# Two-layer conditioned linear attention on one core: where eps, offset and variance are computed, z in its own SBUF pair, and the loads of x

**Profiler page.** The page is one execution under the profiler, slowest core; times in us unless marked ns, Lnnn a source line. Parts: engine busy times, 40 slices in busy tenths (PEclk is TensorE's granted clock), DMA queues, the critical chain, the costliest instruction groups (busy, mean ns, idle before and its releaser), DMA issues.

```text
span 324.9 us, 8984 instructions
## 1 busy us (share of the span) xinstructions
PE 275.3 (85%) x2778; PEld 198.2 (61%) x2778; DVE 276.8 (85%) x872; ACT 216.2 (67%) x495; POOL 250.6 (77%) x268
## 2 busy tenths in 40 slices
PE   2459950989999999999999999799999999986443
PEld 1247630767877666666666777577777767766221
DVE  3653813899999999999999999999999999998721
ACT  1330770597567787777778888788888889874210
POOL 2200100499979999999999999899999999999990
PEclk9955995899899999999999999999999999999758
DMA  6890496287446557476576465466767667845737
GB/s 220 264 270 16 40 251 183 55 248 122 99 103 124 111 89 143 88 126 126 105 100 135 84 133 129 100 101 157 121 101 131 114 99 164 196 100 117 176 80 243
DMA packets 90990, 43.59 MB, mean 134 GB/s; under 512 B 71936, under 2 KB 85056, under 8 KB 90944
## 3 DMA queue, kind: packets, MB, share of 16 engines
q1 hardware_dynamic: 84048, 34.90, 54.0%
q10 hardware_dynamic: 6896, 8.13, 7.9%
HBM read 21.94 MB, written 4.29 MB: 81 GB/s over the span
## 4 chain that ended last, share of the span: by engine, by line
PE 40%; DVE 24%; issue 15%; DMA 11%; ACT 4%; POOL 3%; ACTq 1%; DVEq 1%; SPq 0%; POOLq 0%
PE ps_qv L1154 13%; DMA x_all<-in_x 7%; PE ps_k L1134 7%; PE ps_eo L1191 6%; PE ps_y L1251 4%; DVE y_stats L928 3%; DVE ps_zg L955 3%; PE ps_y L1103 3%; DVE y_n L917 3%; DVE x_stats L767 2%; DVE x_all L972 2%; DVE q_max L853 2%; PE ps_eq L1206 2%; PE ps_eq L1225 2%; PE ps_eo L1172 2%
## 5 line engine op out<-in xcount | busy, mean ns | idle before, releaser
L580 POOL TENSOR_SCALAR y_z<-y_n,y_mv,y_rstd 128x256 f32<-128x256 f32 x64 | 77.6, 1219 | 3.4
L1154 PE MATMUL ps_qv<-w_hi,zt_hi 128*128 128x512 f16 x128 | 49.4, 386 | 3.4 <-DVE q_sub L863 1.8
L1251 PE MATMUL ps_y<-att_e,eq_t 128*128 128x132 f32 (+1 forms) x256 | 37.5, 292 | 14.0 <-DVE att_e L882 10.7
L1154 PE MATMUL ps_qv<-w_hi,zt_lo 128*128 128x512 f16 x128 | 49.3, 385 | 0.0
L1154 PE MATMUL ps_qv<-w_lo,zt_hi 128*128 128x512 f16 x128 | 49.2, 385 | 0.0
L1251 PEld LDWEIGHTS ps_y<-att_e,eq_t 128*128 128x128 f32 x256 | 34.1, 199 | 23.2 <-issue 21.7
L389 ACT ACTIVATE ps_zg<-x_all,x_shift,x_rstd 128x256 f32<-128x256 f32 x64 | 33.7, 559 | 17.8 <-DVE x_shift L797 17.5
L546 POOL TENSOR_TENSOR x_rstd<-x_ve,neg_half 128x2 f32<-128x2 f32 x32 | 22.8, 712 | 28.9 <-ACT ps_zg L389 16.7
L1191 PE MATMUL ps_eo<-wo_hi,gt_hi 128*128 128x256 f16 x128 | 36.4, 284 | 10.2 <-DVE x_all L972 9.1
L1134 PE MATMUL ps_k<-zt_hi,w_hi 128*128 128x256 f16 x128 | 35.4, 277 | 8.9 <-DMA zt_lo<-z_lo 7.8
L595 POOL TENSOR_TENSOR h_half<-y_z,film_ab 128x512 f32<-128x512 f32 x32 | 40.7, 1271 | 1.5
(11 more groups left out here) (87 smaller groups left out, 699.5 us busy)
## 6 DMA issues: line engine op xcount, KB each, us to landing
film_ab<-film_rows SPq DMA_DIRECT2D x32, 256.0 KB, 3.7
m_row<-mask_rows SPq DMA_DIRECT2D x32, 128.0 KB, 3.9
out<-x_all SPq DMA_DIRECT2D x16, 256.0 KB, 3.2
x_all<-in_x ACTq DMA_DIRECT2D x1, 2560.0 KB, 13.6
wemb<-in_w_emb ACTq DMA_DIRECT2D x2, 1024.0 KB, 6.1
x_all<-in_x ACTq DMA_DIRECT2D x1, 1024.0 KB, 8.6
w_raw<-in_w_in SPq DMA_DIRECT2D x1, 768.0 KB, 4.8
w_raw<-in_w_in ACTq DMA_DIRECT2D x1, 768.0 KB, 5.7
```

The source lines that it names most:

```text
L580: last = pool.tensor_scalar(part(y_z[p], t), part(y_n[p], t), y_mv[p][:, 2 * t:2 * t + 1], y_rstd[p][:, t:t + 1], ALU.subtract, ALU.mult)
L1154: last = mm(part(ps_qv, t, BANK), zz[p][:, (t * C + c) * P:(t * C + c + 1) * P], w[l][:, c * W + D:(c + 1) * W], start=(n == 0), stop=(n = ...
L1251: last = mm(ps_y[:, t * BANK + c * E:t * BANK + (c + 1) * E], eq_t[p][:, c * S + t * P:c * S + (t + 1) * P], part(att_e[l][p], c, E), star ...
```

**Starting point.**

| | us |
|---|---|
| median of three runs | 328.49 |
| the three runs | 324.43, 328.49, 328.51 |
| the profiled execution | 327.58 |
| its span on the core | 324.9 |
| PE, DVE, ACT, POOL busy | 275.3, 276.8, 216.2, 250.6 |

**Task.**

```python
xn = _ln(x, ln_w, ln_b)
q = softmax((xn @ Wq + bq).reshape(b, t, h, dh), axis=-1)     # over a head's features
k = softmax((xn @ Wk + bk).reshape(b, t, h, dh), axis=1)      # over the tokens
v = (xn @ Wv + bv).reshape(b, t, h, dh)
att = einsum('bnhd,bnhl->bhdl', k, v)
y = einsum('bnhd,bhdl->bnhl', q, att).reshape(b, t, d)
scale, shift = split(silu(emb) @ W_emb + b_emb, 2)            # per sequence
hh = _ln(y, ln2_w, ln2_b) * (1.0 + scale) + shift
return x + silu(hh) @ W_out + b_out
```

**Patch.**

- y's eps: `y_mv` has three columns per tile, the third set to EPS once, and y_variance is a sum (TENSOR_REDUCE) over variance and EPS in place of a TENSOR_SCALAR.
- y's mean: a new DVE operation y_offset makes y_shift = -mean * rstd; normalise_y is now y_n * rstd + shift and waits for y_shift.
- x_variance moves from DVE to POOL.
- z has an SBUF pair of its own, which x_normalise writes and z_high and z_low read; the bank, now `ps_g`, holds the gate only, and the waits between the two are gone.
- The load of sequences 6 to 15 becomes two: 6 to 9 at step 0 and 10 to 15 at step 2 of later_loads.
- The order of operations in every `step(s)` and all lags are new.

```diff
-        ps_zg = bank("ps_zg")
+        ps_g = bank("ps_g")
...
                 if s == 0:
                     load_chunked(wo_raw[0], w_out[0], C, w_late_in[0])
                     load_chunked(wemb[0], w_emb[0], EC, w_late_in[0])
+                    load_sequences(6, 4, x_in[3])
...
-                if s == 3:
-                    load_sequences(6, B - 6, x_in[3])
+                if s == 2:
+                    load_sequences(10, B - 10, x_in[4])
...
-            def x_normalise(a, bank_before):
+            def x_normalise(a):
...
-                if bank_before.exists:
-                    act.wait_ge(g_lo_ready, bank_before.index + 1)
-                elif j > 0:
-                    act.wait_ge(z_lo_ready, j)
+                if not a.first_two:
+                    act.wait_ge(z_lo_ready, j - 1)
                 for t in range(T):
-                    last = nc.scalar.activation(part(ps_zg, t), part(sequence_of(a), t), ACT.Identity,
+                    last = nc.scalar.activation(part(z[p], t), part(sequence_of(a), t), ACT.Identity,
...
+            def x_variance(a):
+                j, p = a.index, a.parity
+                pool.wait_ge(x_stats_ready, j + 1)
+                if not a.first_two:
+                    pool.wait_ge(x_rstd_ready, j - 1)
+                pool.tensor_scalar(x_ve[p][:, :], x_mv[p][:, 1:2 * T:2], Z_SCALE ** -2, EPS * Z_SCALE ** -2, ALU.mult, ALU.add)
...
             def normalise_y(a):
-                pool.wait_ge(y_rstd_ready, j + 1)
+                pool.wait_ge(y_shift_ready, j + 1)
...
-                    last = pool.tensor_scalar(part(y_z[p], t), part(y_n[p], t), y_mv[p][:, 2 * t:2 * t + 1],
-                                              y_rstd[p][:, t:t + 1], ALU.subtract, ALU.mult)
+                    last = pool.tensor_scalar(part(y_z[p], t), part(y_n[p], t), y_rstd[p][:, t:t + 1],
+                                              y_shift[p][:, t:t + 1], ALU.mult, ALU.add)
...
-                vec.scalar_tensor_tensor(z_lo[p][:, :], ps_zg[:, :], Z_SCALE, z_hi[p][:, :], ALU.add, ALU.subtract)
+                vec.scalar_tensor_tensor(z_lo[p][:, :], z[p][:, :], Z_SCALE, z_hi[p][:, :], ALU.add, ALU.subtract)
...
-                vec.tensor_scalar(y_ve[p][:, :], y_mv[p][:, 1:2 * T:2], EPS, None, ALU.add)
+                vec.tensor_reduce(y_ve[p][:, :], y_mv[p][:, :].rearrange("p (t k) -> p t k", k=3)[:, :, 1:3], AX_X, ALU.add)
+
+            def y_offset(a):
+                j, p = a.index, a.parity
+                dve.wait_ge(y_rstd_ready, j + 1)
+                if not a.first_two:
+                    dve.wait_ge(y_z_ready, j - 1)
+                vec.scalar_tensor_tensor(y_shift[p][:, :], y_mv[p][:, 0:3 * T:3], -1.0, y_rstd[p][:, :], ALU.mult, ALU.mult)
...
-                do(normalise_y, item(s, 9))
...
+                do(normalise_y, item(s, 12))
```

More of the change, by code:

```diff
@@ L509, in step @@
-                if s == 12:
-                    out_weights_high(1)
[L511 to L519, removed]
+                if s == 7:
+                    film_rows(0)
+                if s == 8:
+                    out_weights_high(0)
@@ L520, in _ @@
+                if s == 0:
+                    cond_half_tanh()
+                do(g_high, item(s, 10))
+                do(v_masked, item(s, 5), 0)
+                do(z_high, item(s, 2))
+                later_loads(s - 2)
+                do(scale_exp_k, item(s, 5))
+                if s == 14:
+                    k_weights_high(1)
+                if s == 17:
+                    out_weights_high(1)
+                do(v_masked, item(s, 5), 1)
+            for s in range(LAST + 10):
                 step(s)
@@ L623, in step @@
             def step(s):
-                do(add_out_bias, item(s, 12))
+                do(x_power, item(s, 5))
                 if s == 0:
                     indicators_in_place()
-                do(y_power, item(s, 9))
-                do(normalise_y, item(s, 9))
[L630 to L633, removed]
-            for s in range(LAST + 12):
+                do(film_scale, item(s, 13))
+                do(film_shift, item(s, 13))
+                do(y_power, item(s, 12))
+                do(add_out_bias, item(s, 15))
+                do(k_scaled_heads, item(s, 10))
+                do(x_variance, item(s, 4))
+                do(normalise_y, item(s, 12))
+            for s in range(LAST + 15):
                 step(s)
@@ L645, in constants @@
                 vec.memset(z_plus[:, :], Z_SCALE)
+                for p in range(2):
+                    vec.memset(y_mv[p][:, 2:3 * T:3], EPS)
                 vec.memset(neg_half[:, :], -0.5).then_inc(consts_made, 1)
@@ L805, in z_low @@
                     dve.wait_ge(zt_lo_in[p], 8 * (j - p))
-                vec.scalar_tensor_tensor(z_lo[p][:, :], ps_zg[:, :], Z_SCALE, z_hi[p][:, :], ALU.add, ALU.subtract)\
+                vec.scalar_tensor_tensor(z_lo[p][:, :], z[p][:, :], Z_SCALE, z_hi[p][:, :], ALU.add, ALU.subtract)\
                    .then_inc(z_lo_ready, 1)
@@ L1030, in step @@
                     fold_columns(1)
+                if s == 20:
+                    qv_weights_low(1)
+                if s == 3:
+                    qv_bias_row(0)
+                do(q_maximum, item(s, 6))
+                if s == 9:
+                    out_weights_low(0)
+                do(x_aggregate, item(s, 0))
+                do(q_shift, item(s, 6))
+                if s == 11:
+                    film_columns(1)
+                if s == 7:
+                    qv_bias_row(1)
+                if s == 24:
+                    out_weights_low(1)
+                if s == 1:
+                    block_masks()
+                if s == 7:
+                    qv_weights(1)
+                if s == 7:
+                    k_weights(1)
+                do(k_shift, item(s, 5))
+                if s == 5:
+                    film_columns(0)
+                do(gate, item(s, 10))
+                do(y_sums, item(s, 7))
+                do(y_offset, item(s, 8))
+                if s == 4:
+                    qv_weights_low(0)
+                do(z_low, item(s, 3))
+                if s == 4:
+                    k_weights_low(0)
                 if s == 3:
                     silu_cond()
-                if s == 3:
-                    qv_weights_low(0)
-            for s in range(LAST + 11):
+                if s == 1:
+                    k_weights(0)
+                if s == 2:
+                    mask_rows()
+                do(x_offset, item(s, 1))
+                do(att_scale, item(s, 6))
+                do(y_divide, item(s, 7))
+                if s == 4:
+                    value_masks()
+                if s == 18:
+                    k_weights_low(1)
+                do(k_sums, item(s, 5))
+            for s in range(LAST + 13):
                 step(s)
```

202 lines of the change are left out of this document (75 added, 127 removed).

**Effect.** The kernel now needs 6.4% less time.

The changed kernel takes 306.19 us (median of four runs, 305.25 to 307.05) against 328.5 for the kernel before beside it; the ratio is 0.936, with a 95% interval of 0.927 to 0.945. The forecast was 316.0 with a range of 308 to 326. Executions of one kernel fall into a faster and a slower group (e3 has 318 to 322 and 324 to 328 us), so the times of the experiments are medians and ranges of those within 1.5% of their kernel's fastest one.

A forecast was written before the change was run, and what follows sets the result against it. POOL was taken as the bound, after a start set by the load of sequences 6 to 15. Start -11.6, layer 0 +0.5, layer 1 -0.7, last items -1.0, weight preparation +0.9: -11.9 us, forecast 316.0, range 308 to 326.

The forecast's parts named there:

- POOL as the bound: After the start, POOL never stops and sets the pace: 8.18 us per layer-0 item, with PE next at 7.51.
- The price of y_z: On POOL, y_z's two instructions per item were priced at 2.41 us, as in the old trace.
- The sum: Whole kernel: terms total -11.9 us, forecast 316.0; POOL items 8.23 in layer 0, 7.78 in layer 1; chance 0.60.
- Rival D: More freed than POOL's sum: layer-1 items at PE's 7.51, last six keep full 2.0; about 311 us; chance 0.09.
- z_low "I take nothing": On DVE, z_low with two SBUF inputs lies beside k_mask and y_z; cost to POOL taken as nothing, at most 0.46.
- Rival C: z_low on DVE holds POOL's port, y_z comes 0.6 us later per item: 18.6 in all, 334.3 us; chance 0.08.
- the wait of 12.12 goes whole: At the start, DVE's 12.12 us wait for x_all vanishes with the split load; first y_z 11.6 earlier.
- The sum of the two is the same in either order: On PE at the start, film_products (6.64 us) ahead of project_k leaves project_qv unmoved; cost nothing.
- Rival B: The re-ordered start gives half back, loads sharing DMA engines with first transposes: gain 5.8, 321.8 us; chance 0.15.
- E: No change after all: x_variance on POOL costs as much as a power, +12.5 us, 328.2; chance 0.05.
- The reduce: y_variance as a reduce frees up to 1 us per item on DVE, worth only 0.13 in the sum.
- y_offset: New DVE instruction expected held until x_plus ends, 1.2 us of DVE; POOL covers it with 1.9 us before y_z.

The follow-up runs named there:

- e3: The kernel before with only the load of sequences 6 to 15 split as in the change: 318.94 us, ratio 0.979.
- e2: The kernel before with only y_z's operations changed to mult, add on the same two scalars: 318.9 us, ratio 0.973.
- e1: The kernel after with y_z's old operations (subtract, mult), y_offset still running and waited for: 332.39 us, ratio 1.015 to before.
- e11: e1 with z_low moved on DVE from behind y_offset to behind y_divide, beside y_z: 324.26 us.
- e5: The kernel after with sequences 6 to 15 again in one load behind the fourth z_high: 317.6 us.
- e10: The kernel after with film_products of layer 0 back behind the first project_k on PE: 312.35 us.
- e6: The kernel after with y_variance as a TENSOR_SCALAR again in place of the reduce: 309.88 us.
- e4: The kernel before with y_z computed by eight pairs of operations, each on every eighth item: 324.56 us in one run.

**Why the prediction was right and wrong.**

**POOL as the bound** was right for the kernel before: shortening nothing but y_z gives 2.7%, some 9 us (e2).

**The price of y_z** is the step that failed. The sum took "y_z 2.41 [...] all pitches from the earlier trace rows" over to the new operations, as if the shape alone set it. It is 1.05, and with the old operations the kernel takes 26.2 us more (e1). In POOL's item that is 1.36 less than the sum had, against 0.76 more in all its other terms. In layer 0 POOL still sets the item, at 7.63; in layer 1 its 7.31 lies below PE's 7.51, which is then the pitch. Rival D's 311 was the nearest time, and its floor, PE's 7.51, is what the layer-1 items fell to, though not for its reason, DVE's microsecond. The last items, which the sum had 1.0 shorter, did not get shorter (36.24 against 36.07); and where it counted fourteen layer-1 items with x work, the trace of before has eleven.

**z_low "I take nothing"** failed too, the other way. It was priced beside y_z, where the old y_z indeed isn't held by a z_lo that begins inside it (e11). It begins ahead of k_mask, or in layer 1 of x_variance (x_ve 0.58 in e1, 0.19 in e11), and holds them: 0.5 us per layer-0 item (e1 against e11), 8 us in all with the old y_z. Rival C had the right mechanism and the wrong victim, and with the old operations the kernel is indeed at 332.4, near C's 334.3. Half of the 16 us above 316 is z_low's place; e11 keeps the other half, with a first y_z at 54.5 where the sum had 51.5, and items of 8.44 and 7.97 where it had 8.23 and 7.78. That the sum was not further off is luck: errors of opposite sign. The Trainium skill, "SBUF — State Buffer", section "Who interferes with whom", has two SBUF inputs on VectorE contend with any GpSimd instruction that reads SBUF. For k_mask (1.02 against 0.50) this trace agrees, and so it does for y_z where z_lo begins first (2.79 in e1); for a z_lo that begins inside the long y_z (2.43 and 0.68 in e11) it doesn't. The 1.14 that the prediction put beside this rule is y_ve's, which has one SBUF input only and is no case of it.

**The load**: "the wait of 12.12 goes whole" was right, and the split is worth 11.4 in the kernel after (e5). "The sum of the two is the same in either order [...] I cost this at nothing" was wrong: film_products' place is worth 6.2 (e10), because the first zt_lo now lands after 12 us and film_products fill that time. Rival B named the cause, transposes slowed by loads in flight, and e3 kept only some 7 of the 12 us. It held against this cause that no other wait of DVE was nearly as long, though DVE waited 8.4 us for film_products in the kernel before (0.8 in the kernel after). In the kernel after project_k stands 8.6 us later than before, and film_products, which then lie ahead of it, cover 6.6 to 7.0 of that, so that project_qv is 1.9 later. The first y_rstd still came at 50.59, near the 50.15 forecast, which is luck in so far as neither move was in the sum. What the start lacks lies behind it: from y_rstd to y_z 2.87 us pass where 1.37 were forecast, since y_z waits 1.42 for y_shift, which stands on DVE behind a y_sums that waits for PE.

**The rest.** E fell: x_variance takes 0.19 on POOL when nothing holds it (0.30 to the next start), near the 0.22 taken. The reduce was put at 0.13 per item; e6 gives 3.7 us in all, 0.12 per item, though the steady layer-0 item is the same with it and without. y_offset costs 0.10, not 1.2. Of y_z's 15.6 us of waits for it, the first 1.42 are the start's; the steady items of layer 0 have none; those of layer 1, 0.40 each, are idle time under PE's pitch; the last items wait up to 2.15, and what that costs was not tried. z's SBUF pair was not tried alone.

**What to carry to other kernels.**

Take a duration from a row only for the same operation with the same operands' form; where the arithmetic of an instruction changes, bound it like one that was never seen, down as well as up. On POOL it paid here to write a difference as a multiply and add, with the shift made once per item. The load moved earlier slowed the transposes that it met, so ask which work covers them, and count the two edits as one. And ask, for two instructions that can hold each other, which one begins first.

**What the runs showed of the hardware that was not expected.**

A TENSOR_SCALAR on POOL over 128x256 with a subtract among its two operations takes 1.22 us, and 0.55 to 0.58 with add and mult only, in either position and with the scalars in either order (e4). Why is not shown. Whether DVE's z_lo, with two SBUF inputs, holds it went by which began first: with z_lo 0.2 us ahead, the pair took 1.45 for 1.09 (the kernel after) and 2.79 for 2.43 (e1); with z_lo begun 0.65 us into the long pair, neither was stretched (e11). A z_lo begun inside the short pair was not seen. The transposes of the first two z_lo took 4.8 to 5.0 us to land before, 9.7 to 10.6 with the 1 MB load of sequences 6 to 9 issued ahead of them (e3) and 12.2 to 12.9 in the kernel after.
